# Weights cast by DMA instead of by ScalarE and GpSimd, and part of the second subtile's projections multiplied early

### What is the reference?

```python
qkv = x @ w_qkv; q, k, v = split(qkv, 3)      # x: [16, 2048, 1024], 16 heads of 64
q, k = elu(q) + 1, elu(k) + 1; kv = k * v
for d in (sigmoid(alpha), sigmoid(beta)):     # two decays for each head
    run_kv, run_k = decay_scan(kv, d), decay_scan(k, d)   # out[t] = d*out[t-1] + in[t]
    out_d = q * run_kv / clip(sum(q * run_k, head), 1e-6)
x = layernorm(x + concat(out_alpha, out_beta) @ w_out)
gate, up = x @ (w_gate/127).T, x @ (w_up/127).T           # int32 weights, 1024 -> 3072
x = layernorm(x + (silu(gate) * up) @ (w_down/127).T)
```

### Which lines change?

- The two staging buffers and all casts by ScalarE and GpSimd go. Weights and subtile 0's x are cast by DMAs on GpSimd's queue, straight from the 32-bit input to their bf16 buffer.
- The ring has 8 slots for the first 16 steps, then 14 (before: 6). wq of pairs 0 to 3 lies in four homes (end of the ring, wg_buf, wu_buf, wq_buf) and is not overwritten in the front.
- k, v and q of subtile 1's pairs 0 to 2 are multiplied in the prologue and in the new first cycle (`hk`, `hv`, `hq`), copied by ScalarE in float32 to free parts of hbuf and the ring (`xk`, `xv`, `xq`) and read from there later.
- The pass that stores a chunk changes: gate 0, 0, 1 to 0, 1; up 2, 3, 4 to 0, 1; down 2, 3, 4 (by pairs) to 0, 0, 1.

```diff
-NR = 6
+NR = 14
+NR0 = 8
+NHELD = 3
-PE_PRO = ("k0 q0 v0 k1 den0.0 den0.1 q1 v1 k2 den1.0 den1.1 q2 v2 tx0 tx1 k3 "
-          "den2.0 den2.1 q3 v3 tx2 tx3 den3.0 den3.1 wp0.5")
+PE_PRO = ("k0 q0 v0 k1 den0.0 den0.1 q1 v1 tx0 tx1 k2 tx2 tx3 den1.0 den1.1 "
+          "hk0 hv0 q2 v2 k3 hq0 den2.0 den2.1 hk1 hv1 q3 v3 hq1 den3.0 den3.1 "
+          "wp0.5")
+PE_C0 = ("w0 hk2 w1 hv2 den0.0 den0.1 ty0 ty1 ty2 ty3 hq2 g0 den1.0 g1 den1.1 "
+         "g2 g3 g4 g5 g6 g7 k3 g8 g9 g10 den2.0 g11 den2.1 g12 v3 g13 g14 q3 "
+         "g15 g16 g17 den3.0 g18 den3.1 g19 g20 g21 g22 g23")
...
 def g_last(m):
-    return 1 if m % 3 == 2 else 0
+    return m % 2
 def u_last(m):
-    return 2 + m % 3
+    return m % 2
 def d_last(i):
-    return 2 + i // 2 % 3
+    return 1 if i % 3 == 2 else 0
...
+    def wq_home(idx, t):
+        if idx == 0:
+            return ring[:, NR0 * 1024 + t * 2048:NR0 * 1024 + (t + 1) * 2048]
+        buf = wg_buf if idx == 1 else wu_buf if idx == 2 else wq_buf
+        return buf[:, t * 2048:(t + 1) * 2048]
+    def held_at(t, a):
+        o = "kvq".index(t) * 2048 + (a * 6144 if a < 2 else NR0 * 1024)
+        return (hbuf if a < 2 else ring)[:, o:o + 2048].bitcast(F32)
...
-        def cast(n, dst):
-            g.wait_ge(s_pst[n % 4], 16 * (n // 4 + 1))
-            g.tensor_copy(dst, pst[:, n % 4 * 1024:n % 4 * 1024 + 1024]
-                          ).then_inc(g_cast, 1)
+        def cast_wq(i):
+            g.dma_start(out=wq_home(i // 3, i % 3),
+                        in_=wq_in[i]).then_inc(c_wq[i], 16)
+        def cast_gu(kind, M):
...
+            if M >= 3:
+                g.wait_ge(used, 2 * (M - 2))
+                if gu_stored(kind, M - 3):
+                    gu_kept(g, kind, (M - 3) % NCK)
...
+            g.dma_start(out=buf[:, slot * 2048:(slot + 1) * 2048],
+                        in_=src[M % NCK]).then_inc(done[slot], 16)
+        def cast_ring(n):
...
+            if ring_last(n) >= 0:
+                g.wait_ge(p_ring, ring_last(n) + 1)
+                ring_stored(g, ring_last(n))
+            src = wo_in[h2 * NJ + i] if kind == "w" else wd_in[h2 * NCK + i]
+            g.dma_start(out=ring_at(n), in_=src).then_inc(
+                c_ring[ring_slot(n)], 16)
```

More of the change, by code:

```diff
@@ L87, with steps @@
 FROM_NEXT = ("k", "v", "q", "den", "ek", "eq", "rc", "kphi", "sk", "kv", "sv",
-             "qphi", "dr", "stc", "nu", "of", "cq", "cwp", "wp", "tx",
+             "qphi", "dr", "stc", "nu", "of", "wp", "tx",
              "ex")
+HELD = ("hk", "hv", "hq", "xk", "xv", "xq")
 FROM_LAST = ("n", "r", "nmb", "sqb", "o")
-def steps(pro, cyc, end):
+def steps(pro, first, cyc, end):
     for cy in range(-1, NSG):
-        for tok in (pro if cy < 0 else cyc if cy + 1 < NSG else end).split():
+        order = pro if cy < 0 else first if cy == 0 else cyc
+        for tok in (order if cy + 1 < NSG else end).split():
             kind = tok.rstrip("0123456789.")
@@ L103, in steps @@
                 sg = cy - 1
+            elif kind in HELD:
+                sg = 1
             if 0 <= sg < NSG:
@@ L165, in is_stored, with ring_slot, ring_last, ring_next @@
     return sg == (0 if kind == "w" else d_last(h2 * NCK + i))
-def ring_loads(n):
-    return sum(not is_cast(k) for k in range(n % NR, n + 1, NR))
-def gu_loads(kind, M):
[L175 to L198, removed]
+def ring_slot(n):
+    return n % NR0 if n < W_STEPS else (n - W_STEPS) % NR
+def ring_last(n):
+    if n < W_STEPS + NR0:
+        return n - NR0
+    return n - NR if n >= W_STEPS + NR else -1
+def ring_next(n):
+    return n + NR0 if n < W_STEPS else n + NR
+def ring_loads(n):
+    return 16 * sum(is_cast(k) == is_cast(n) and ring_slot(k) == ring_slot(n)
+                    for k in range(n + 1))
+def held(idx):
+    return NPR <= idx < NPR + NHELD
+def held_no(t, a):
+    return 3 * a + "kvq".index(t)
+def live(idx):
+    return idx - min(max(idx - NPR, 0), NHELD)
+def gu_loads(kind, M):
+    return 16 * sum(gu_cast(kind, k) == gu_cast(kind, M)
+                    for k in range(M % 3, M + 1, 3))
+def gu_stores(kind, M):
+    return 16 * sum(gu_stored(kind, k) for k in range(M % 3, M + 1, 3))
+def ring_stores(n):
+    return 16 * sum(is_stored(k) and ring_slot(k) == ring_slot(n)
+                    for k in range(n + 1))
 def build_nc():
@@ L328, in build_nc @@
     s_ring = [sem(f"s_ring{i}") for i in range(NR)]
+    c_wq = [sem(f"c_wq{i}") for i in range(12)]
+    c_wg = [sem(f"c_wg{i}") for i in range(3)]
+    c_wu = [sem(f"c_wu{i}") for i in range(3)]
+    c_ring = [sem(f"c_ring{i}") for i in range(NR)]
     s_out = sem("s_out")
@@ L333, in build_nc @@
     st_wq = [sem(f"st_wq{i}") for i in range(12)]
[L334 to L337, removed]
+    st_wg = [sem(f"st_wg{i}") for i in range(3)]
+    st_wu = [sem(f"st_wu{i}") for i in range(3)]
+    st_ring = [sem(f"st_ring{i}") for i in range(NR)]
     p_bc = sem("p_bc")
@@ L389, in cvap, with ring_landed, gu_landed, wq_landed @@
         return cv_sb[0:parts, CV[name][0]:CV[name][0] + 1]
-    def ast(i):
-        return hbuf[:, i % 3 * 4096:i % 3 * 4096 + 4096].bitcast(F32)
-    def ring_stored(eng, n):
[L397 to L401, removed]
+    def ring_landed(eng, n):
+        eng.wait_ge((c_ring if is_cast(n) else s_ring)[ring_slot(n)], ring_loads(n))
+    def gu_landed(eng, kind, M):
+        if kind == "g":
+            done = c_wg if gu_cast(kind, M) else s_wg
+        else:
+            done = c_wu if gu_cast(kind, M) else s_wu
+        eng.wait_ge(done[M % 3], gu_loads(kind, M))
+    def wq_landed(eng, idx, t):
+        if idx < NPR:
+            eng.wait_ge(c_wq[3 * idx + t], 16)
+        elif idx < 2 * NPR:
+            eng.wait_ge(c_wq[9 + t], 16)
+        else:
+            eng.wait_ge(s_wq[t], 16 * (idx - 2 * NPR + 1))
+    def wq_stored(eng, i):
+        eng.wait_ge(st_wq[i], 16)
+    def gu_kept(eng, kind, m):
+        M = (g_last(m) if kind == "g" else u_last(m)) * NCK + m
+        eng.wait_ge((st_wg if kind == "g" else st_wu)[m % 3],
+                    gu_stores(kind, M))
+    def ring_stored(eng, n):
+        if is_stored(n):
+            eng.wait_ge(st_ring[ring_slot(n)], ring_stores(n))
+    def wo_kept(eng, i):
+        ring_stored(eng, w_step(0, i // NJ, i % NJ))
+    def wd_kept(eng, i):
+        ring_stored(eng, n_step(d_last(i), i // NCK, i % NCK))
     def x_t(sg):
@@ L471, in fill_p, with store_wq, store_ring @@
-        def fill_p(n):
-            s.wait_ge(g_cast, n + 1)
-            stage_p(n + 4)
+        def store_wq(i):
+            wq_landed(s, i // 3, i % 3)
+            s.dma_start(out=wq_s[i], in_=wq_home(i // 3, i % 3)).then_inc(
+                st_wq[i], 16)
+        def store_ring(n):
+            if n < NSTEP and is_stored(n):
+                kind, sg, h2, i = ring_source(n)
+                ring_landed(s, n)
+                s.dma_start(
+                    out=wo_s[h2 * NJ + i] if kind == "w" else wd_s[h2 * NCK + i],
+                    in_=ring_at(n)).then_inc(st_ring[ring_slot(n)], 16)
@@ L505, in load_gu @@
             slot = M % 3
[L506 to L509, removed]
+            for kind, buf, src, used, done in (
+                    ("g", wg_buf, wg_s, p_g, s_wg),
+                    ("u", wu_buf, wu_s, p_u, s_wu)):
                 if gu_cast(kind, M):
[L511 to L520, removed]
+                    continue
+                gu_kept(s, kind, m)
+                if gu_stored(kind, M - 3):
+                    gu_kept(s, kind, (M - 3) % NCK)
+                s.wait_ge(used, 2 * (M - 2))
+                s.dma_start(out=buf[:, slot * 2048:(slot + 1) * 2048],
+                            in_=src[m]).then_inc(done[slot], 16)
@@ L522, in load_ring, with store_gu @@
+        def store_gu(kind, M):
+            if M >= NSG * NCK or not gu_stored(kind, M):
+                return
+            slot = M % 3
+            buf, dst, st = ((wg_buf, wg_s, st_wg) if kind == "g"
+                            else (wu_buf, wu_s, st_wu))
+            gu_landed(s, kind, M)
+            s.dma_start(out=dst[M % NCK],
+                        in_=buf[:, slot * 2048:(slot + 1) * 2048]).then_inc(
+                            st[slot], 16)
         def load_ring(n):
+            if n >= NSTEP or is_cast(n):
+                return
@@ L523, in load_ring @@
             kind, sg, h2, i = ring_source(n)
-            here = ring[:, n % NR * 1024:(n % NR + 1) * 1024]
+            i += h2 * (NJ if kind == "w" else NCK)
             if kind == "w":
[L526 to L531, removed]
-            else:
[L533 to L544, removed]
+                wo_kept(s, i)
+            else:
+                wd_kept(s, i)
+            if ring_last(n) >= 0:
+                s.wait_ge(p_ring, ring_last(n) + 1)
+                ring_stored(s, ring_last(n))
+            else:
+                s.wait_ge(v_kv, NPR + NHELD)
+                s.wait_ge(a_q, NPR + NHELD)
@@ L546, in load_f @@
```

(187 more changed lines are left out.)

200 lines of the change are left out of this document (88 added, 112 removed), and 7 rows, old and new, of the table DVE_C0.

### Where does the old version spend its time?

The page is one execution under the profiler, slowest core; times in us unless marked ns, Lnnn a source line. Parts: engine busy times, 40 slices in busy tenths (PEclk is TensorE's granted clock), DMA queues, the critical chain, the costliest instruction groups (busy, mean ns, idle before and its releaser), DMA issues.

```text
span 1722.8 us, 24013 instructions; the slowest of 8 cores (1708.9 to 1722.8 us)
## 1 busy us (share of the span) xinstructions
PE 1607.4 (93%) x7247; PEld 725.9 (42%) x7394; DVE 987.2 (57%) x1170; ACT 725.7 (42%) x823; POOL 330.8 (19%) x284
## 2 busy tenths in 40 slices
PE   5675699899999999999999999999999999999998
PEld 2232344344444444444444444444444444444443
DVE  3964777366774687466764657545864556612212
ACT  3662556134551265423561355421664245611412
POOL 0003164253442522242310411001100000000000
PEclk9888899899999999999999999999999999999999
DMA  8979699787997979878886968756655645354931
GB/s 246 258 223 300 208 241 285 253 239 234 282 280 241 268 241 261 249 239 279 238 238 198 267 193 248 207 183 198 208 153 179 168 149 183 123 159 124 288 126 49
DMA packets 173999, 374.95 MB, mean 218 GB/s; under 512 B 68403, under 2 KB 68404, under 8 KB 173876
## 3 DMA queue, kind: packets, MB, share of 16 engines
q1 hardware_dynamic: 165812, 351.40, 67.7%
q0 software_dynamic: 8064, 22.02, 4.9%
HBM read 320.93 MB, written 46.14 MB: 213 GB/s over the span
## 4 chain that ended last, share of the span: by engine, by line
PE 78%; DMA 8%; ACT 5%; issue 3%; SPq 3%; DVE 2%; POOL 1%; another core or an unknown queue 0%; ACTq 0%; DVEq 0%; POOLq 0%
PE C_ps L723 16%; PE D_ps L723 15%; PE A_ps L691 10%; PE D_ps L832 7%; PE C_ps L832 7%; PE C_ps L808 6%; PE D_ps L808 6%; PE B_ps L691 5%; DMA pst<-wu 3%; ACT junk L958 1%; SPq L490 1%; DMA wo_s<-ring 1%; DMA xy<-x 1%; PE B_ps L768 1%; ACT L995 1%
## 5 line engine op out<-in xcount | busy, mean ns | idle before, releaser
L723 PE MATMUL C_ps<-y1T,wg_buf 128*128 128x512 bf16 x1510 | 362.6, 381 | 11.1 <-ACT sgb L995 9.8
L723 PE MATMUL D_ps<-y1T,wu_buf 128*128 128x512 bf16 x1501 | 361.8, 381 | 3.8 <-POOL wu_buf L631 2.0
L1132 DVE TENSOR_TENSOR hbuf<-D_ps,sgb 128x512 bf16<-128x512 f32 x192 | 130.4, 682 | 202.0 <-PE D_ps L723 113.4
L995 ACT ACTIVATE sgb<-C_ps,cv_sb 128x512 bf16<-128x512 f32 x192 | 129.1, 687 | 250.6 <-PE C_ps L723 229.7
L723 PEld LDWEIGHTS C_ps<-y1T,wg_buf 128*128 128x128 bf16 x1536 | 149.9, 98 | 196.0 <-issue 19.6
L723 PEld LDWEIGHTS D_ps<-y1T,wu_buf 128*128 128x128 bf16 x1536 | 150.9, 98 | 185.5 <-issue 6.2
L958 ACT ACTIVATE junk<-work,stat 128x1024 bf16<-128x1024 f32 x60 | 68.8, 1147 | 362.2 <-DVE stat L1117 229.1
L691 PE MATMUL A_ps<-xT,wq_buf 128*128 128x512 bf16 x880 | 201.7, 379 | 0.8
L631 POOL CAST wu_buf<-pst 128x1024 bf16<-128x1024 int32 x96 | 131.7, 1394 | 332.2 <-PE D_ps L723 288.4
L832 PE MATMUL C_ps<-ring,hbuf 128*128 128x512 bf16 x609 | 183.3, 381 | 4.3 <-DMA ring<-wd_s 3.5
L832 PE MATMUL D_ps<-ring,hbuf 128*128 128x512 bf16 x614 | 184.3, 381 | 0.5
(11 more groups left out here) (138 smaller groups left out, 1522.9 us busy)
## 6 DMA issues: line engine op xcount, KB each, us to landing
pst<-wu SPq DMA_DIRECT2D x96, 512.0 KB, 7.9
pst<-wd SPq DMA_DIRECT2D x96, 512.0 KB, 5.4
wq_buf<-wq_s SPq DMA_DIRECT2D x84, 512.0 KB, 5.4
wg_buf<-wg_s SPq DMA_DIRECT2D x80, 512.0 KB, 4.9
ring<-wo_s SPq DMA_DIRECT2D x112, 256.0 KB, 3.2
wu_buf<-wu_s SPq DMA_DIRECT2D x48, 512.0 KB, 5.0
ring<-wd_s SPq DMA_DIRECT2D x72, 256.0 KB, 3.1
pst<-wg SPq DMA_DIRECT2D x32, 512.0 KB, 7.5
```

Source lines behind the costliest of these rows:

```text
L723: m = t.matmul(ps[:, U % 2 * 512:U % 2 * 512 + 512], wbuf[:, woff + ki * 128:woff + (ki + 1) * 128], y1T[:, ki * ST:(ki + 1) * ST], start= ...
L995: s.activation(sgb[U % 4][:], C_ps[:, U % 2 * 512:U % 2 * 512 + 512], AF.Silu, scale=cvap("inv127")).then_inc(a_sil, 1)
L1132: v.tensor_tensor(hbuf[:, a * ST:(a + 1) * ST], D_ps[:, U % 2 * 512:U % 2 * 512 + 512], sgb[U % 4][:], OP.mult).then_inc(v_h, 1)
```

### How long did it take before?

| what | value |
|---|---|
| time, median of 3 runs (lowest to highest) | 1717.09 us (1715.7 to 1719.8) |
| span of the profiled execution, slowest core | 1722.8 us |
| spans of the 8 cores | 1708.9 to 1722.8 us |
| PE busy | 1607.4 us, 93% |
| DVE, ACT, POOL busy | 987.2, 725.7, 330.8 us |
| mean granted clock, core 0 | 0.976 |
| q1 (hardware queue), q0 (GpSimd's queue) | 351.40 MB and 67.7%, 22.02 MB and 4.9% of the 16 engines |
| HBM read, written | 320.93 MB, 46.14 MB |
| load `pst<-wu` of 512 KB, issue to landing | 7.9 us (median of 96) |

### What did the forecast say?

TensorE bounds the kernel from 324 us on, unchanged; the loss is in the front. Pass 0 ending 40 to 50 us earlier, less a few for queue and stores, gives 1679 us, between 1650 and 1712.

### What happened to the run time?

Change in run time: -0.73%.

The changed kernel takes 1705.48 us (median of 6 runs) against 1719.32 us for the kernel before in the same comparison. The ratio is 0.9927, with a 95% interval of 0.9911 to 0.9943: faster by 0.7%, some 12.5 us. The profiled execution has a span of 1703.2 us.

What follows compares the result with a forecast made beforehand.

Steps and rivals of the forecast that it cites:

- Where the time lies: Front: TensorE busy only 121 of the first 195 us; from 324 us to the end busy 1366 of 1398 us.
- Held products, 31 us of work into idle time: Front: nine groups of subtile 1, 3.45 us each, fill TensorE's waits for subtile 0's scans, 31 us in all.
- Casts off the path: Front: x copies, ScalarE casts and ring rounds (21.06 us store wait) leave the path; in pass 0, load and GpSimd cast.
- End of pass 0 at 275 to 285 us: Gate and up units start near 165 us, take 105 to 115; pass ends there instead of 324, gaining 40 to 50.
- I take off a few for the longer way through one queue and for stores that now crowd pass 1.: Deduction of a few us from the 40 to 50 us gained by the end of pass 0.
- 318 GB/s of reading for the casts: Casting DMAs on GpSimd's queue read at about 318 GB/s with the engines to themselves.
- The strongest way to the other side: Casting DMAs too slow, starving TensorE some 35 us in each of passes 0 and 1: 1745 us; chance of slower 0.13.

### Why was the prediction right in direction and wrong in size?

The prediction was 1679 us, 40 us faster; measured were 1705.5 us, 0.7% or about 12.5 us faster. The main cause of the small gain: the four DMA transposes that bring the x of subtile 2 into place, on the sync engine's queue, now meet the casting loads on GpSimd's queue. They take 23 to 39 us instead of 10 to 12, the casts and loads beside them land late too, and together with what waits behind them they cost TensorE about 27 us. With the same x copied without the transpose, the median span of the cores was 1669.5 us, against 1696.4 us for the changed kernel and 1712.0 us before. So the front, the first 330 us, gained about what was forecast, 42.5 us, and 27 of them were lost again. (The 42.5 us include the little that the transposes had cost TensorE before: it waited 4.5 to 8.8 us there for wo_s.)

- *Where the time lies.* I placed the loss in the front and held the rest to be bound by TensorE. That stands: the first gate unit starts at 163.4 us on the profiled core (forecast: near 165; before: 194.6), and after the front TensorE's waits are as small as before. From the start of subtile 1's out projection to the end, its waits for wo_s left out, the changed kernel takes 1401.2 us and the kernel before 1401.3, though HBM reads fell from 320.93 to 283.19 MB.
- *Held products, 31 us of work into idle time.* Holding, that is multiplying subtile 1's products early, is worth 16 to 18 us by the core spans: with nothing held and the rest as changed, their median was 1714.3 us. The mechanism is right and the size was too large. Up to the first gate unit it brought 11 us and three groups (10.4 us) more done, so 21 of the 31 us went into idle time; where the rest went no run separates. A wait of 9.2 us for ScalarE remains in the first cycle.
- *Casts off the path.* With nothing held the first gate unit came at 176.4 us, some 18 us before that of the kernel before. TensorE's wait for VectorE ahead of the second half of the out projection, 15.6 us before, had been the end of a chain through ScalarE's cast into the ring and a store of the ring of 21.06 us; it was 2.5 us in that run.
- *End of pass 0 at 275 to 285 us.* It came at 281.6 us, inside the range (269.6 to 283.7 us on the eight cores). I had measured it against 324 us, a place in the middle of subtile 1's out projection; like for like the kernel before stands at 317.0. The gain was 35.4 us and not 40 to 50, since TensorE waited 10.9 us for a cast of wg that landed late beside the transposes.
- *The step that failed: "I take off a few for the longer way through one queue and for stores that now crowd pass 1."* The term should have been about 27 us, and its reason was wrong. The new stores crowd nothing: with the old store passes the cores whose clock stayed up had a median of 1694.2 us, against 1696.4 us with the new ones. The queue's longer way was not the trouble either: it is as long in the run with x copied, which ended at 1669.5 us. I counted DMA as bytes and engine share (318 GB/s of reading for the casts; 301 was seen over the first 350 us), and did not ask what else runs on the engines at that moment. The page of before gave a hint: 68403 of its 173999 packets are under 512 B, and 3841 of these fell into the 13 us in which four transposes ran.
- *The strongest way to the other side* was that casting DMAs land too slowly for three weight buffers, at some 35 us a pass. A part of it came true: beside the transposes a cast of wg took 26.5 us to land (median 8.6), and TensorE waited 10.9 us for it, on four of eight cores. But it is no lasting rate: with the transposes replaced by plain copies of the same bytes TensorE waited at most 5.0 us in sum for one kind of weight buffer on any core, pass 1 included.

The order of the sync queue is part of it. With the transposes issued after 14 loads of wo instead of before, the median core span fell from 1696.4 to 1685.4 us, and a wait of 14 us for the transposed x was left. With nearly nothing loaded on the other queue, the transposes took 6.0 us and the cores ended at 1668.5 us; that run also loads less, so it shows the cause only together with the copy.

The Trainium skill, "DMA: Bandwidth & Descriptors", section on queues, rings and completion order, says that an engine goes round robin between the queues it has work for, a packet at a time. No trace here shows the turns, and the counts do not bear them out in the profile's packets: while the transposes ran on core 5, one queue moved 3373 packets and the other 697; whether the profile and the page mean the same by a packet is not shown. What the traces show is the price of sharing: the packets of the transposes' queue took 28 ns each with a quiet second queue and 46 or 136 ns each beside the casts.

### What carries over to other kernels?

Moving work from an engine to a DMA queue changes what every other DMA meets. List the transfers of many small packets (transposes above all), look which bulk traffic will run beside them on another queue, and check what is queued behind them on the engine that issues them. A copy of the same bytes without the transpose is a cheap test of what they cost. And measure a milestone at the same instruction in both kernels, and on all cores, before forecasting a gain from it.

### What did the runs show of the hardware that was not expected?

**Transposes are slowed unevenly.** In one execution of the changed kernel, with starts within 7.6 us of each other, four cores needed 36 to 39 us and the four others 23 to 27. On core 7 (236 to 259 us) a packet of q1, the sync engine's queue, took 46 ns and one of q0, GpSimd's, 340 ns; on core 5 (234 to 272 us) 136 and 451 ns, for about as many packets. So on core 7 a packet of the transposes' queue took no longer than in the kernel before (47 ns there); what had shrunk is the queue's share of the engines' time, from 103.4 to 42.5%. What decides between the two is open.

**A pair of cores at a lower clock in a dense front.** In several runs the cores 0 and 1, 2 and 3, 4 and 5 or 6 and 7 were granted less clock than the rest up to about 220 us. From the run with the plain copy of x, core 5 (stretch and its length; busy us of TensorE, its weight loads, VectorE, ScalarE and GpSimd with their instructions; granted clock, DMA share, GB/s):

```profile
75.00:110.00 35.00, 33.26 (x128) 13.62 (x126) 22.36 (x21) 14.03 (x14) 1.06 (x2) 0.81 0.78 161
110.00:145.00 35.00, 33.26 (x128) 13.60 (x126) 28.27 (x32) 12.07 (x12) 5.27 (x10) 0.81 0.79 153
```

and core 7 of the same execution:

```profile
75.00:110.00 35.00, 33.16 (x154) 14.92 (x153) 26.59 (x25) 14.03 (x14) 1.06 (x2) 1.00 0.85 194
110.00:145.00 35.00, 33.09 (x145) 14.37 (x144) 30.46 (x34) 12.29 (x12) 5.28 (x10) 0.95 0.80 171
```

TensorE is as busy on one as on the other, 33.3 and 33.2 of 35 us, and does 128 matmuls where the other does 154; a group of 16 takes 4.20 instead of 3.45 us. The other core of each pair does as its neighbour, 126 matmuls at 0.81 on core 4 and 144 at 1.00 on core 6. The granted 0.81 lies between the two levels of the clock, 1.2 and 2.4 GHz. In the six experiments the cores with a mean clock under 0.974 ended 14 to 23 us after the others in the mean, and they set the kernel's time in those runs. Of the kernel before 6 of 120 core spans in the experiments' comparisons had a mean clock under 0.974, of the kernel with nothing held 21 of 64, of the one with the old store passes 16 of 56, of the changed kernel none of 32. What brings it about is open.
